# A graph network's third dense stage: the last of four row tiles by way of ScalarE and GpSimd, one-pass transposes, and 23 instead of 17 blocks kept on the chip

## The edit

In the third stage, tile j = 3 of each block is scaled out of PSUM by ScalarE (`scale_last`), and GpSimd adds the constant row (`move_last`) and later normalizes the tile (`norm_last`); VectorE does three scale-and-shift operations instead of four, ScalarE three normalizations instead of four. The transposes of r are issued as `is_transpose` and come first, and the product of the rows adds to them. Layer 2 keeps 23 blocks on the chip, with six more places in the load ring and in r; the third stage takes six kept blocks first, and one more behind every four loaded ones. The loads of h2 are issued six blocks ahead of their own order.

```diff
--- before.py
+++ after.py
@@ -18,8 +18,9 @@
 FP = 260
 C = F // P
 J = 4
-HELD, KEPT = 4, 17
+HELD, KEPT = 4, 23
 KEPT_WEIGHTS, KEPT_FREE, FREE_USED = 3, 2, 512
+IN_STORE_RING = HELD + 4 + KEPT_WEIGHTS + KEPT_FREE
 HELD_SUMS = 16
 POOL_FROM = 20
 HOLD = HELD + HELD_SUMS
@@ -714,7 +715,9 @@
             if n < size:
                 return space[:, n] if len(space.shape) == 3 else space[:, n * C * B:(n + 1) * C * B]
             n -= size
-        return h[:, (len(stores) + n) % 4]
+        if n < 4:
+            return h[:, (len(stores) + n) % 4]
+        return ring[:, (len(loads) + n - 4) % 4] if n < 8 else r[:, (KEPT + n) % 2].rearrange("p c e -> p (c e)")
 
     def target(g):
 
@@ -867,8 +870,8 @@
             if not layer2(g) and free >= 0:
                 for q in range(4):
                     act.wait_ge(halved_in[q], 16 * (free + 1))
-            ringed = g - (2 * NB - 4)
-            if ringed >= 0:
+            ringed = g - (2 * NB - KEPT) - IN_STORE_RING
+            if 0 <= ringed < 4:
                 act.wait_ge(stored[(len(stores) + ringed) % 4], 16 * ((len(stores) + ringed) // 4))
             if g == 2 * NB - KEPT + HELD:
                 for q in range(4):
@@ -971,7 +974,15 @@
 
     NB = S.NB
     h2, y, r, u, o, raw_wl, small = K.shared_sums
-    order = second.kept + [k for k in range(NB) if k not in second.kept]
+    kept = [4, 5, 6, 7, *range(8, 13), *range(HELD), *range(13, KEPT)]
+    loaded = [k for k in range(NB) if k not in second.kept]
+    places = [("kept", n) for n in kept[0:6]]
+    for n, first_block in enumerate(range(0, len(loaded), 4)):
+        places += [("loaded", m) for m in range(first_block, min(first_block + 4, len(loaded)))]
+        places += [("kept", n) for n in kept[6 + n:7 + n]]
+    order = [second.kept[n] if kind == "kept" else loaded[n] for kind, n in places]
+    place_of = {place: k for k, place in enumerate(places)}
+    assert sorted(order) == list(range(NB)) and all(place_of["kept", n] < NB // 2 - 8 for n in range(8, 11))
     twice = small[:, 0:P]
     st = small[:, P:P + 24 * J].rearrange("p (n j s) -> p n j s", n=4, s=3)
     v, rs = (small[:, 256 + n * 8 * J:256 + (n + 1) * 8 * J].rearrange("p (n j) -> p n j", n=4) for n in range(2))
@@ -983,6 +994,7 @@
     relu_done, summed, st1_done, u_done, st2_done, o_done = (
         sem("d3_relu"), sem("d3_summed"), sem("d3_st1"), sem("d3_u_done"), sem("d3_st2"), sem("d3_o_done"))
     v_done, rs_done, nb_done, root_kept = sem("d3_v_done"), sem("d3_rs_done"), sem("d3_nb_done"), sem("d3_root")
+    last_scaled, last_moved, last_normed = sem("d3_last_scaled"), sem("d3_last_moved"), sem("d3_last_normed")
 
     def real(k):
         return 0 <= k < NB
@@ -997,15 +1009,19 @@
         rows, out_rows = node_rows(A["y"], S), node_rows(A["out"], S)
 
         def load(k):
-            if k >= KEPT:
-                sp.wait_ge(relu_done, k - 3)
-                sp.dma_start(h2[:, k % 4], A["h2"][order[k]]).then_inc(h2_full[k % 4], 16)
             if k >= 4:
                 sp.wait_ge(summed, k - 3)
             sp.dma_start(y[:, k % 4], rows(order[k])).then_inc(y_full[k % 4], 16)
 
+        def load_h2(k):
+            kind, m = places[k]
+            if kind == "loaded":
+                sp.wait_ge(relu_done, place_of[("loaded", m - 4) if m >= 4 else ("kept", 4 + m)] + 1)
+                sp.dma_start(h2[:, m % 4], A["h2"][order[k]]).then_inc(h2_full[m % 4], 16)
+
         def store(k):
             sp.wait_ge(o_done, k + 1)
+            sp.wait_ge(last_normed, k + 1)
             sp.wait_ge(root_kept, k + 1)
             some = slice(S.dup if order[k] == NB - 1 else 0, P)
             sp.dma_start(out_rows(order[k])[some], o[some, k % 4].rearrange("p j f -> p (j f)")).then_inc(o_out[k % 4], 16)
@@ -1016,7 +1032,11 @@
             load(k)
         for q in range(4):
             sp.wait_ge(second.stored[q], 16 * ((second.stores - 1 - q) // 4 + 1))
+        for k in range(6):
+            load_h2(k)
         for k in range(NB + 3):
+            if k + 6 < NB:
+                load_h2(k + 6)
             if k + 4 < NB:
                 load(k + 4)
             if k == NB // 2:
@@ -1030,31 +1050,34 @@
     def _(pe):
         pe.wait_ge(twice_done, 1)
         for k in range(NB):
-            pe.wait_ge(y_full[k % 4], 16 * (k // 4 + 1))
+            pe.wait_ge(relu_done, k + 1)
             if k >= 4:
                 pe.wait_ge(u_done, k - 3)
+                pe.wait_ge(last_scaled, k - 3)
             else:
                 pe.wait_ge(second.h_done, 2 * NB - (3, 2, 0, 0)[k])
             for two in range(J // 2):
-                pe.matmul(pN[k % 4][:, 2 * two:2 * two + 2].rearrange("p j f -> p (j f)"), twice[:],
-                          y[:, k % 4, two * 2 * F:(two + 1) * 2 * F], start=True, stop=False)
-            pe.wait_ge(relu_done, k + 1)
-            for j in range(J):
-                for cc in range(C):
-                    last = pe.matmul(pN[k % 4][:, j, cc * P:(cc + 1) * P], r[:, k % 4, cc, j * P:(j + 1) * P], K.ident[:],
-                                     start=False, stop=j % 2 == 1 and cc == C - 1)
+                for j in (2 * two, 2 * two + 1):
+                    for cc in range(C):
+                        pe.matmul(pN[k % 4][:, j, cc * P:(cc + 1) * P], r[:, k % 4, cc, j * P:(j + 1) * P], K.ident[:],
+                                  is_transpose=True, start=j % 2 == 0 and cc == 0, stop=False)
+                if two == 0:
+                    pe.wait_ge(y_full[k % 4], 16 * (k // 4 + 1))
+                last = pe.matmul(pN[k % 4][:, 2 * two:2 * two + 2].rearrange("p j f -> p (j f)"), twice[:],
+                                 y[:, k % 4, two * 2 * F:(two + 1) * 2 * F], start=False, stop=True)
             last.then_inc(summed, 1)
 
     @block.scalar
     def _(act):
         def relu(k):
-            if k >= KEPT:
-                act.wait_ge(h2_full[k % 4], 16 * ((k - KEPT) // 4 + 1))
+            kind, n = places[k]
+            if kind == "loaded":
+                act.wait_ge(h2_full[n % 4], 16 * (n // 4 + 1))
             else:
-                act.wait_ge(second.h_done, 2 * NB - KEPT + k + 1)
+                act.wait_ge(second.h_done, 2 * NB - KEPT + n + 1)
             if k >= 4:
                 act.wait_ge(summed, k - 3)
-            block_k = second.kept_at(k) if k < KEPT else h2[:, k % 4]
+            block_k = second.kept_at(n) if kind == "kept" else h2[:, n % 4]
             for cc in range(C):
                 last = act.activation(r[:, k % 4, cc], block_k[:, cc * B:(cc + 1) * B], ACT.Relu,
                                       bias=K.coef2[:, 1, cc:cc + 1], scale=K.coef2[:, 0, cc:cc + 1])
@@ -1066,15 +1089,26 @@
             act.wait_ge(u_done, k + 1)
             if k >= 4:
                 act.wait_ge(o_out[k % 4], 16 * (k // 4))
-            for j in range(J):
+            for j in range(J - 1):
                 last = act.activation(o[:, k % 4, j, 0:F], u[:, k % 3, j], ACT.Identity, bias=nb[:, n, j:j + 1],
                                       scale=rs[:, n, J + j:J + j + 1])
             last.then_inc(o_done, 1)
 
+        def scale_last(k):
+            act.wait_ge(rs_done, batches(k - 3))
+            if k >= 3:
+                act.wait_ge(last_normed, k - 2)
+            act.activation(u[:, k % 3, J - 1], pN[k % 4][:, J - 1], ACT.Identity,
+                           scale=rs[:, (k - 3) % 4, J - 1:J]).then_inc(last_scaled, 1)
+
         act.wait_ge(second.coef_ready, 1)
         for k in range(6):
             relu(k)
+        scale_last(0)
+        scale_last(1)
         for k in range(NB):
+            if k + 2 < NB:
+                scale_last(k + 2)
             normed(k)
             if k + 6 < NB:
                 relu(k + 6)
@@ -1085,6 +1119,19 @@
         second.coef_pool(pool)
         pool.memset(o[:, :, :, F:FP], 0.0).then_inc(pads_clear, 1)
         pool.wait_ge(pads_clear, 1)
+        def move_last(k):
+            pool.wait_ge(last_scaled, k + 1)
+            pool.tensor_tensor(out=u[:, k % 3, J - 1], in0=u[:, k % 3, J - 1], in1=K.base[:], op=ALU.add).then_inc(last_moved, 1)
+
+        def norm_last(k):
+            n = (k - 1) % 4
+            pool.wait_ge(nb_done, k + 1)
+            pool.wait_ge(last_moved, k + 1)
+            if k >= 4:
+                pool.wait_ge(o_out[k % 4], 16 * (k // 4))
+            pool.tensor_scalar(out=o[:, k % 4, J - 1, 0:F], in0=u[:, k % 3, J - 1], scalar1=rs[:, n, 2 * J - 1:2 * J],
+                               scalar2=nb[:, n, J - 1:J], op0=ALU.mult, op1=ALU.add).then_inc(last_normed, 1)
+
         for n in range(-3, NB - 1):
             a, b, at = n + 3, n + 1, n % 4
             now = slice(0 if real(a) else J, 2 * J if real(b) else J)
@@ -1109,32 +1156,42 @@
                     pool.wait_ge(o_out[b % 4], 16 * (b // 4))
                 pool.tensor_tensor(out=o[:, b % 4, :, F], in0=v[:, at, J:2 * J], in1=rs[:, at, J:2 * J],
                                    op=ALU.mult).then_inc(root_kept, 1)
```

(28 more changed lines are left out.)

## The program it belongs to

```python
def reference(x, src, dst, edge_attr_256, edge_attr_256_n2, edge_type_2, ...):
    # _L0_gnn_ref, nodes N = 50000, H = 256
        edge_feat = jax.nn.gelu((x[src_idx] + edge_attr) @ W_pre + b_pre, approximate=False) * bases
        aggr = jax.ops.segment_sum(edge_feat, dst_idx, num_segments=N)
        y = x + aggr
        h = jnp.maximum(_bn(y @ W1 + b1, g1, be1), 0.0)     # mean and variance over all nodes
        h = jnp.maximum(_bn(h @ W2 + b2, g2, be2), 0.0)
        return y + h
    # _L1_gnn_ref: relation MLPs on x[src], segment_sum to dst, gates i, g, o, three-layer MLP
    ...
    x = _layernorm(x + _L0_gnn_ref(x, edge_index, edge_attr_256, edge_attr_256_n2, ...), axis=-1)
    x = _layernorm(x + _L1_gnn_ref(x, src, dst, edge_type_2, ...), axis=-1)
    return x
```

## Baseline

| what | value |
|---|---|
| time, median of 3 runs | 2026.75 us (2025.66 to 2027.77) |
| the profiled execution's own time | 2025.66 us |
| its span | 2023.9 us |
| busy in the span: PE, DVE, ACT, POOL | 1759.1, 1592.8, 1285.0, 1174.1 us |
| the third stage | about 916 to 1328 us of the span |
| ACT, normalization of u to o (L1070) | 392 of 589 ns |
| ACT, relu (L1059) | 196 of 0.80 us |
| PE, product of the rows (L1039) | 392 of 611 ns |
| PE, transposes as products (L1044) | 1568 of 276 ns |
| DVE, scale and shift (L1133) | 392 of 474 ns |
| DVE, statistics of pN and of u (L1118) | 196 of 681 ns and 196 of 695 ns |
| POOL, power (L1104) | 1.66 us per batch |

### One profiled run, no edit

One profiled execution on the slowest core, in us unless ns is written; L12 is line 12 of the kernel. 1 busy time (PEld: TensorE's weight loads), 2 busy tenths in 40 slices (PEclk: granted clock), 3 DMA queues, 4 the chain that ended last, 5 costly groups with the idle time before them and its releaser, 6 DMA issues. The chain is left out here.

```text
span 2023.9 us, 27314 instructions
## 1 busy us (share of the span) xinstructions
PE 1759.1 (87%) x8655; PEld 1397.0 (69%) x8655; DVE 1592.8 (79%) x2313; ACT 1285.0 (63%) x1792; POOL 1174.1 (58%) x1278
## 2 busy tenths in 40 slices
PE   4577489999998999998999999813999999999994
PEld 3465368888886888876666666612788888888883
DVE  4678546766767989887999999941788888888883
ACT  2334336665657998976888888820666666666663
POOL 7457446676785634334556556565287577765553
PEclk8789889999999999999999999966999999999997
DMA  9999999999996999954999999935155533322210
GB/s 337 347 349 391 358 356 344 336 339 336 340 243 151 288 380 366 384 199 170 344 387 384 406 405 388 349 123 156 31 160 147 154 94 90 92 83 74 56 43 28
DMA packets 187566, 506.47 MB, mean 250 GB/s; under 512 B 26355, under 2 KB 79505, under 8 KB 187168
## 3 DMA queue, kind: packets, MB, share of 16 engines
q1 hardware_dynamic: 129888, 379.91, 51.0%
q0 software_dynamic: 47136, 73.62, 16.1%
q10 hardware_dynamic: 10400, 51.20, 6.7%
HBM read 323.94 MB, written 236.25 MB: 277 GB/s over the span
## 5 line engine op out<-in xcount | busy, mean ns | idle before, releaser
L608 POOL DMA_INDIRECT scratch_y<-sums,k_target x196 | 311.9, 1591 | 156.7 <-issue 82.8
L1070 ACT ACTIVATE d_o<-d_u,d_free 128x256 f32<-128x256 f32 x392 | 203.3, 589 | 63.6 <-POOL d_free L1107 63.1
L1044 PEld LDWEIGHTS d_pN<-k_ident,d_r 128*128 128x128 f32 x1568 | 191.8, 193 | 52.2 <-issue 46.4
L1039 PE MATMUL d_pN<-d_y,d_free 128*128 128x512 f32 x392 | 191.5, 611 | 32.8 <-DVE d_u L1133 30.5
L1044 PE MATMUL d_pN<-k_ident,d_r 128*128 128x128 f32 x1568 | 192.5, 276 | 4.9 <-ACT d_r L1059 4.9
L844 ACT ACTIVATE d_part_h<-pT 128x1024 fp32r<-128x1024 f32 x98 | 100.6, 1027 | 147.3 <-PE pT L810 113.6
L908 DVE TENSOR_TENSOR d_part_l<-pT,d_part_h 128x1024 fp32r<-128x1024 f32 x98 | 119.9, 1224 | 85.2 <-ACT d_part_h L844 73.7
L253 POOL DMA_INDIRECT k_ring<-in_x,k_src x100 | 123.7, 1237 | 70.4 <-PE pT L281 42.0
L1104 POOL TENSOR_TENSOR d_free<-d_free,k_minus_half 128x8 f32<-128x8 f32 (+1 forms) x100 | 163.8, 1638 | 0.2
L1133 DVE SCALAR_TENSOR_TENSOR d_u<-d_pN,d_free,k_base 128x256 f32<-128x256 f32 x392 | 161.1, 474 | 0.0
L1483 ACT ACTIVATE e_gate<-pG,k_gate_b 128x512 f32<-128x512 f32 (+1 forms) x150 | 98.4, 673 | 76.8 <-PE pG L64 57.1
(11 more groups left out here) (249 smaller groups left out, 5235.9 us busy)
## 6 DMA issues: line engine op xcount, KB each, us to landing
scratch_h<-d_h SPq DMA_DIRECT2D x159, 512.0 KB
out<-d_o SPq DMA_DIRECT2D x97, 520.0 KB, 5.8
k_ring<-scratch_y SPq DMA_DIRECT2D x98, 512.0 KB
d_y<-scratch_y SPq DMA_DIRECT2D x98, 512.0 KB, 7.8
scratch_y<-in_x ACTq DMA_DIRECT2D x25, 2000.0 KB
d_h<-scratch_h SPq DMA_DIRECT2D x81, 512.0 KB, 7.1
k_ring<-scratch_h SPq DMA_DIRECT2D x78, 512.0 KB
attr<-in_attr_t SPq DMA_DIRECT2D x25, 512.0 KB
```

What stands on the lines that cost most here:

```text
L608: pool.indirect_dma_start(out=A["y"], out_offset=bass.IndirectOffsetOnAxis(ap=K.target[:, t:t + 1], axis=0), in_=K.sums[:, t], in_offset=N ...
L1039: pe.matmul(pN[k % 4][:, 2 * two:2 * two + 2].rearrange("p j f -> p (j f)"), twice[:], y[:, k % 4, two * 2 * F:(two + 1) * 2 * F], start=T ...
L1044: last = pe.matmul(pN[k % 4][:, j, cc * P:(cc + 1) * P], r[:, k % 4, cc, j * P:(j + 1) * P], K.ident[:], start=False, stop=j % 2 == 1 and ...
L1070: last = act.activation(o[:, k % 4, j, 0:F], u[:, k % 3, j], ACT.Identity, bias=nb[:, n, j:j + 1], scale=rs[:, n, J + j:J + j + 1])
```

## On the chip

New time over old: 1.0023, so close to no change.

The changed kernel takes 2028.01 us (median of 31 runs, 2021.00 to 2037.27) against 2023.28 us of the kernel before in runs beside it (31 runs, 2016.42 to 2031.35). The ratio is 1.0023, with a 95% interval of 1.0012 to 1.0033: slower, by about 4.7 us.

A forecast was written before the change was run, and what follows sets the result against it. The third stage was taken as bound by VectorE, then by a VectorE-GpSimd loop of 4.07 us. From 2026.75 us, 2.5 us for the blocks and 2.5 us for the fill were subtracted: about 2022 us, between 2001 and 2037.

The forecast's parts named there:

- The loop that holds the changed kernel: Third stage: VectorE's statistics wait for GpSimd's addition behind its batch, the next batch for them; period forecast 4.07 us.
- The addition as 0.6 us: Third stage, GpSimd: adding 256 elements with two inputs was estimated at 0.6 us, between 0.4 and 0.9 us.
- 3.47 us plus the addition: Loop sum: 0.15 us to the batch, 2.56 us batch, some 0.1 us VectorE wake, 0.66 us last pair, plus the addition.
- a gain of 2 to 3 us in the steady blocks: Third stage's blocks: with a period of 4.07 us, only 2 to 3 us of a possible 39 us are left.
- The margin for the slower side: Third stage: an addition of 0.75 us or more makes the loop 4.22 us and the kernel 2037 us; slower, chance 0.24.
- The fill: Third stage's first blocks: one-pass transposes shorten each by nearly 1 us while VectorE waits, 2 to 3 us together.
- VectorE's own sum: Third stage: one of four scale-and-add operations leaves VectorE, about 0.41 us of 1.64; back to back, the period is 3.69 us.
- GpSimd's own sum: Third stage: GpSimd's work per block, with a last normalization of about 0.6 us, is 3.8 us and doesn't set the pace.
- The six blocks more: Third stage: six more blocks kept on chip, and their spreading, lower traffic, so DMA needs less than 4.1 us a block.

## Looking back

### Why the prediction was wrong

The prediction was 2022 us, faster with a chance of 0.5; the kernel is slower, 2028.01 against 2023.28 us, ratio 1.0023. The loop that holds the changed kernel was named, but its largest unknown term was put too low, and one cost was not seen.

- **The main cause.** Moving the last tile closed a loop between VectorE and GpSimd: VectorE's last statistics of a block wait for GpSimd's addition, the addition stands behind GpSimd's whole batch, and the next batch waits for those statistics. The loop takes 4.13 us, where VectorE's own work had taken 4.10 us and would now take 3.70 us (as the first 15 blocks show once the addition is placed earlier). With the addition moved one batch earlier, and no work left out, the period fell to 3.90 us and the kernel to 2007.1 us, a ratio to before of 0.9908 (0.9877 to 0.9939). With the tile alone moved in the kernel before, the loss stayed (ratio 1.0034); with the tile back on VectorE and the rest of the change kept, it was gone (0.9993, interval 0.9977 to 1.0009).
- **The addition as 0.6 us: the step that failed.** The prediction summed the loop to 3.47 us plus the addition; the trace has 2.52 + 0.04 + 0.70 + 0.15 = 3.41 us plus the addition. The addition was put at 0.6 us from a one-input cast of 1024 elements (1.1 us) and a tensor_scalar of 128 elements (0.56 us), and it takes 0.73 us for 256 elements with two inputs; cut to 128 elements it took 0.455 us, so an element costs 2.1 ns, where the cast by itself costs at most 1.1 ns. The second of those rows was a poor price as well: it is a single instance, beside work of VectorE, and a tensor_scalar of 256 elements on the same engine takes 0.56 us too. So a gain of 2 to 3 us in the steady blocks became a loss of 3.5 us (94 steps of 4.133 in place of 4.096 us). The last step, where VectorE waits 1.51 us for the addition, adds 1.2 us, the first is 0.4 us shorter, and over the 97 the loss is 4.3 us.
  The Trainium skill's page GPSIMD Engine Reference, section "Performance versus the Vector engine", gives 4497 ns for such an addition of 2048 elements on GpSimd. An estimate from this figure is 2.2 ns an element, and the 2.1 ns here agree. Taken times 256 that estimate would be 0.56 us, too low for the 0.73 us measured, of which 0.18 us don't grow with the size by the two sizes run here.
- **The margin for the slower side, and luck.** The prediction put the slower kernel at an addition of 0.75 us, a loop of 4.22 us and 2037 us (its own terms give 2036 us). With the measured 0.73 us its own sum would have been a loop of 4.20 us and about 2034 us, by an estimate; 4.13 us came out because the rest of the loop was 0.06 us shorter than summed (VectorE woke in 0.04 us and not in 0.1 us, the batch took 2.52 us and not 2.56 us, the last pair 0.70 us and not 0.66 us). That the measured 2028.01 us lies near the forecast all the same owes something to terms that cancel: the shorter rest of the loop against the end of the stage and the smaller gain in the fill. The break-even in the steady blocks is at an addition of 0.69 us (4.10 - 3.41), 0.63 us by the prediction's own 3.47 us. To be faster by over 0.2% it needed, by its own terms, less than about 0.61 us, 43% of its range of 0.4 to 0.9 us if that is spread evenly; the chance of 0.50 was a little more than that.
- **The fill (the stage's first blocks, before the steady pace) as 2 to 3 us of gain: mis-sized.** One-pass transposes were to save nearly 1 us in each of the first blocks. The blocks of the fill did come closer together, 2.60 us apart in place of 3.5 to 3.6 us, but the first came 1.7 us later after the batch norm's coefficients were written (7.04 us in place of 5.38 us). The product of the rows had run before the relu was there; now it adds to the transposes and waits behind them. And TensorE's granted clock, at 0.50 when the fill began, was back at 1.00 only 6.72 us after the coefficients in this trace, 5.43 us in the one before. With the tile put back on VectorE and the clock back at 5.34 us, the first block came at 6.36 us and the fill gained 0.9 us; so the ordering costs the first block 1.0 us and the clock of this execution the rest. The gain was 0.3 us in this pair of traces.
- **The end of the stage: not seen.** The last normalization on GpSimd ran beside VectorE's cast of 3200 elements and took 2.19 us in place of 0.56 us; the next stage's first gather came 8.1 to 8.2 us after GpSimd's last operation in every trace, and so came 10.30 us after the start of the cast in place of 8.09 us. With the cast held back until the normalization was done, the normalization took 0.56 us, and the gather came 8.07 us after the start of the cast. That cost 2.2 us, 1.6 us of them by the stretch, and the drain of the last blocks another 0.5 us.
  The Trainium skill's page SBUF — State Buffer, section "SBUF: two separate sides", has VectorE and GpSimd share one pair of ports under an exclusive lock, which a VectorE operation takes in a two-port mode or with two inputs from SBUF, and which whichever starts first holds for its whole instruction. The trace agrees with a lock, in that the normalization ended only 0.26 us after the cast (1330.61 and 1330.35 us); it doesn't show the order, since the normalization is recorded as starting 0.05 us ahead of the cast and yet was the one held up, and no run here shows the mode of the cast.
- **What was right.** VectorE's own sum as the bound before, 0.4 us less work for it by the move (1.25 in place of 1.64 us a block; 3.69 us a block forecast for VectorE alone, 3.70 us seen), the loop itself, and that neither ScalarE, TensorE nor the DMA engines would set the pace. GpSimd's own sum, put at 3.8 us, is 3.90 us, which sets nothing in the changed kernel but is the pace once the loop is open. The six blocks more that stay on the chip brought nothing that can be measured.

### What to carry to other kernels

When work leaves the bound engine for another one, sum the cycle of waits between the two, not only the load of each: here both had idle time in every turn (0.32 and 0.34 us), and the period was set by the chain through both. Where a link of that chain has its input ready a turn before it is used, as GpSimd's addition had, place the link one turn ahead in its engine's program; that alone made the difference between a ratio of 1.0023 and one of 0.9908. Look, too, at what the helping engine's last operation will run beside, and what starts behind it: here that end of the stage cost 2.2 us. Price a two-input operation from a two-input row; where the break-even lies inside the range of a price that isn't measured, the chances have to say so.

### What was not expected of the hardware

- GpSimd's addition of two f32 inputs: 0.729 us for 256 elements a partition, 0.455 us for 128, so 2.1 ns an element and about 0.18 us fixed by these two sizes; its scale-and-bias with one tensor input took 0.56 us for 256 (0.573 us in the mean with the one stretched instance below).
- The 128x256 normalization on GpSimd took 2.19 to 2.20 us in the four traces in which VectorE cast 128x3200 f32 beside it, and 0.56 us with the cast behind it.
- From GpSimd's last operation of this stage to its first gather of the next lie 8.13 to 8.16 us in all seven traces; from ScalarE's last operation it is 6.17 to 8.87 us, from VectorE's 2.72 to 4.83 us.
- The hand-over from GpSimd to VectorE took 0.04 us, that from VectorE to GpSimd 0.15 us.
- The DMA engines at a share of 0.98 to 1.02 were no floor: they moved 361 GB/s at a share of 0.98 in the changed kernel, and 385 GB/s at 1.01 with the shorter period.
- TensorE's granted clock stayed at 1.00, the 2.4 GHz level, in the steady stretch with TensorE busy for 67 of 100 us in turns of transposes and products, as it had with 92 of 100 us before. In the fill it was at 0.50, the 1.2 GHz level, until 5.34 to 7.09 us after the coefficients (seven traces), behind a pause of TensorE (6.69 us in the changed kernel), and the same product of the rows took 1.75 us in one execution and 1.07 us in another.
